# Moving four transfers of a two-layer attention kernel within its loop: image store, image load, last head's stack fills

## The diff under test

The store of the finished image moves from unit 23 to unit 20 of ScalarE's program, and the load of the next image into the same buffer, which waits for that store, from unit 28 to unit 25 of SyncE's program. Both occur in every third group. The four fills of head 3's stack, which stood ahead of unit 0 of every group, now stand in unit 4 (the two from `qk_a`) and in unit 6 (the two from `rel_a`), behind the `next_h` of that unit.

```diff
             with sp.Fori(0, ROUNDS) as i:
                 for s in range(GPR):
                     group, p = i * GPR + s, (s + 1) % 2
-                    place_m_qk(HPG - 1)
-                    place_m_rel(HPG - 1)
                     for u in range(UNITS):
                         c, j = u // HPG, u % HPG
                         if c < CHUNKS - 1:
...
-                        if u == 28 and s % GPI == 0:
+                        if u == 25 and s % GPI == 0:
                             image = 2 * i + s // GPI
                             old = xtok[(s // GPI + 1) % 2]
                             with sp.If(image < B - 1):
...
                         for turned in range(HPG):
                             if u == PLACE_AT[s][turned]:
                                 place_max(turned, p, BODY_NO[s, ("turn", turned)], i)
+                        if u == 4:
+                            place_m_qk(HPG - 1)
+                        if u == 6:
+                            place_m_rel(HPG - 1)
                         for turned in range(HPG - 1):
...
-                if u == 23 and s % GPI == 0:
+                if u == 20 and s % GPI == 0:
                     read(act, BODY_NO[s, ("proj", 2)], i)
                     act.dma_start(o_img[bass.ds((2 * i + s // GPI + B - 1) % B, 1)][0],
                                   xtok[(s // GPI + 1) % 2][:]).then_inc(x_stored, 16)
```

## The program it belongs to

```python
def _L0_conv_ref(x, qkv_w, qkv_b, proj_w, proj_b, rel_pos_h, rel_pos_w):
    ...
    attn = jnp.einsum('bqc,bkc->bqk', q * scale, k)
    Rh = _get_rel(rel_pos_h, h)
    Rw = _get_rel(rel_pos_w, w)
    r_q = q.reshape(b * NH, h, w, HD)
    rel_h = jnp.einsum('bhwc,hkc->bhwk', r_q, Rh)
    rel_w = jnp.einsum('bhwc,wkc->bhwk', r_q, Rw)
    attn = (attn.reshape(b * NH, h, w, h, w) + rel_h[:, :, :, :, None] + rel_w[:, :, :, None, :]).reshape(b * NH, h * w, h * w)
    attn = jax.nn.softmax(attn, axis=-1)
    out = attn @ v
    out = out.reshape(b, NH, h, w, HD).transpose(0, 2, 3, 1, 4).reshape(b, h, w, c)
    return out @ proj_w.T + proj_b
...
x = x + _L0_conv_ref(_gn(x), ...)
x = x + _L1_conv_ref(_gn(x), ...)   # the same attention with the second layer's weights
return x
```

## Where the time went without the edit

| what | before |
| --- | --- |
| median of 3 runs | 4133.16 us (4131.93 to 4139.16) |
| the profiled execution's own time | 4130.51 us |
| its span | 4128.8 us |
| TensorE matmul (PE) busy | 3720.1 us, 90% |
| TensorE weight load (PEld) busy | 1922.5 us, 47% |
| VectorE (DVE) busy | 2662.6 us, 64% |
| ScalarE (ACT) busy | 1888.0 us, 46% |
| GpSimd (POOL) busy | 832.1 us, 20% |
| granted TensorE clock, mean | 0.963 of full speed |
| moved by DMA | 492.31 MB, mean 119 GB/s |

### Profiler output for the unedited kernel

How to read it: one execution, slowest core, us unless ns; L and a number is a source line. 1 busy time by engine, 2 the same in 40 slices (tenths; PEclk the granted TensorE clock), 3 DMA queues, 4 the chain that set the end, 5 groups by cost and what they waited for, 6 DMA issues and landing times.

```text
span 4128.8 us, 79364 instructions
## 1 busy us (share of the span) xinstructions
PE 3720.1 (90%) x24532; PEld 1922.5 (47%) x24532; DVE 2662.6 (64%) x4612; ACT 1888.0 (46%) x3423; POOL 832.1 (20%) x396
## 2 busy tenths in 40 slices
PE   3899999999989998999989999899999999989998
PEld 2444445444444544445445444444445445444544
DVE  4666665666656666666666666666666666656665
ACT  0244444454444444444444444445444544444443
POOL 3122121212211221122112111221122112211221
PEclk7799999999999999999999999999999999999999
DMA  5344543455344444544444344444543454345444
GB/s 135 88 112 112 142 121 104 109 144 131 97 125 123 124 113 117 135 119 106 129 125 123 99 129 125 115 112 125 141 112 104 127 132 125 100 130 127 111 118 102
DMA packets 201853, 492.31 MB, mean 119 GB/s; under 512 B 61029, under 2 KB 102021, under 8 KB 191589
## 3 DMA queue, kind: packets, MB, share of 16 engines
q10 hardware_dynamic: 116012, 329.75, 31.5%
q1 hardware_dynamic: 85376, 156.84, 14.1%
HBM read 202.86 MB, written 193.97 MB: 96 GB/s over the span
## 4 chain that ended last, share of the span: by engine, by line
PE 62%; DVE 9%; DMA 6%; issue 6%; ACT 6%; ACTq 5%; POOL 4%; SPq 2%; POOLq 0%; DVEq 0%
PE ps_u L1033 15%; PE ps_m L997 15%; PE ps_s L1023 12%; PE ps_m L988 9%; DVE mx L768 7%; PE ps_m L951 4%; ACT probs L663 3%; DMA qs<-d_h 3%; PE ps_m L1052 2%; DMA qm<-rel_a 2%; PE ps_m L960 2%; POOL qx L482 2%; POOL rel_b L480 2%; ACTq L563 2%; ACT rel_b L545 1%
## 5 line engine op out<-in xcount | busy, mean ns | idle before, releaser
L768 DVE TENSOR_REDUCE mx<-ps_m 128x1 f32<-128x512 f32 x3136 | 2004.7, 684 | 1151.8 <-PE ps_m L997 1143.6
L663 ACT ACTIVATE probs<-ps_s 128x512 f32<-128x512 f32 x3072 | 1684.0, 599 | 1375.9 <-PE ps_s L1023 961.4
L1023 PE MATMUL ps_s<-qs,ks 128*128 128x512 f32 x3072 | 1290.6, 454 | 148.5 <-ACT probs L663 95.9
L997 PE MATMUL ps_m<-km,qm 80*128 80x512 f32 x3136 | 1229.6, 445 | 103.7 <-ACT rel_b L545 33.2
L1023 PEld LDWEIGHTS ps_s<-qs,ks 128*128 128x128 f32 x3072 | 568.3, 191 | 785.2 <-ACT probs L663 446.1
L1033 PE MATMUL ps_u<-probs,vv 128*32 128x512 f32 x6176 | 851.3, 624 | 27.1 <-DVE att L865 26.2
L997 PEld LDWEIGHTS ps_m<-km,qm 80*128 80x128 f32 x3136 | 584.3, 195 | 617.3 <-DVE mx L768 231.3
L988 PE MATMUL ps_m<-qx,tab 128*128 128x32 bf16 x9600 | 458.0, 206 | 39.9 <-POOL qx L482 34.9
L988 PEld LDWEIGHTS ps_m<-qx,tab 128*128 128x128 bf16 x9600 | 406.8, 105 | 153.5 <-issue 91.5
L480 POOL TENSOR_TENSOR rel_b<-qk,qx 64x1024 f32<-64x1024 f32 x50 | 121.5, 2429 | 1635.7 <-DVE qx L751 1635.7
L493 POOL TENSOR_TENSOR rel_a<-rel_b,zero 128x1024 fp32r<-128x1024 f32 x100 | 189.3, 1893 | 981.7 <-ACT rel_b L545 981.7
(11 more groups left out here) (86 smaller groups left out, 1229.3 us busy)
## 6 DMA issues: line engine op xcount, KB each, us to landing
qm<-rel_a SPq DMA_DIRECT2D x398, 128.0 KB, 3.5
qs<-d_w ACTq DMA_DIRECT2D x196, 256.0 KB
qs<-d_h SPq DMA_DIRECT2D x1344, 32.0 KB
ks<-d_k ACTq DMA_DIRECT2D x98, 384.0 KB
qs<-d_q ACTq DMA_DIRECT2D x98, 384.0 KB
d_q<-qk_a ACTq DMA_DIRECT2D x98, 256.0 KB, 3.4
d_k<-qk_a ACTq DMA_DIRECT2D x98, 256.0 KB, 4.3
d_w<-rel_a ACTq DMA_DIRECT2D x49, 512.0 KB, 3.1
```

The costliest lines, as they stand in the source:

```text
L663: nc.scalar.activation(probs[:, unit % RING, HALF * step:HALF * step + HALF], ps_s[n % BANKS][:], ACT.Exp).then_inc(exp_done, 1)
L768: nc.vector.tensor_reduce(mx[:, j, n // 2, n % 2:n % 2 + 1], bank[no % BANKS][:], AX.X, ALU.max).then_inc(free[no % BANKS], 1)
L997: nc.tensor.matmul(dst[:], qm[0:M_ROWS, j, P * (n // 2):P * (n // 2) + P], km[0:M_ROWS, j, HALF * (n % 2):HALF * (n % 2) + HALF], start=Tr ...
L1023: nc.tensor.matmul(ps_s[n % BANKS][:], ks[p][:, j, P * c:P * c + P], qs[p][:, j, cols], start=True, stop=True).then_inc(scores_ready, 1)
```

## A guess before measuring

TensorE, busy for 90% of the span, was taken to bound the kernel; at most 28.5 + 15.1 = 43.6 us come off, about two thirds expected: 4133 - 29 = 4104 us, 8 times in 10 between 4086 and 4126 us.

## On the chip

Run time went down by 1.1%.

The change made the kernel faster: 4099.8 us (median; 4073.86 to 4102.11) beside 4136.16 us for the kernel before on the same chip (four runs of each), a ratio of 0.9893 (95% interval 0.9848 to 0.9938). The profiled executions span 4098.9 us and 4128.8 us, 29.9 us apart; busy times hardly differ (TensorE 3708.7 us beside 3720.1 us), so 18.5 of the 29.9 us are time in which TensorE idled, and the other 11.4 us are the same 24,532 matmuls done a little faster.

What follows compares the result with a forecast made beforehand.

Steps and rivals of the forecast that it cites:

- the waits on the first stack go: At the next group's start, TensorE's waits for position rows of head 0's stack: 28.5 us in 16 groups, at most, come off.
- moving the last head's fills frees up to 15.1 us of waits for height rows: With head 3's fills in units 4 and 6, nothing stands ahead of the first height row; at most 15.1 us come off.
- height rows would queue behind the moved load or the moved fills: Some height rows of units 5 to 7 and of 26 and 27 now queue behind a fill or the load; not sized separately.
- some of the gain turns into waiting for VectorE: Some of what TensorE gains it will wait for VectorE instead; no unit or separate size given.
- the store might not be done when SyncE reaches the load: At unit 25 SyncE stands still, height rows of units 26 and 27 come late: 16 times 2 us, for 4136 us.
- The third that was taken off in advance: Of at most 43.6 us only about two thirds, 29 us, were expected, for queueing height rows and waits for VectorE.

## Afterwards

### Why the prediction was right in its sum and wrong in its parts

Forecast were 4104 us; measured were 4099.8 us. The main cause was named rightly. A group's work runs in 32 units, and in every third group an image is loaded. Before, the load of the next image (768 KB) stood in SyncE's queue ahead of the position rows of the next group's first stack, those landed 5.84 us after their issue instead of 3.22 us in the groups without a load (medians of 16), and TensorE, which was ready for them, idled 28.5 us in 16 waits. With the load three units earlier they land after 3.10 us and the waits are gone. Moving nothing but the load gave 0.9865 of the time before (0.9839 to 0.9891), some 50 us; putting the load behind the fills of its own unit, without moving it to another unit, gave 0.9866 (0.9837 to 0.9895). In the trace before, hardly a packet of the fills starts while the load's are under way: at most 3 between the 101st and the 900th of its 1,024, in each of the 16 groups. So the order within the queue was what cost the time. This agrees with the Trainium skill, "DMA: Bandwidth & Descriptors", section "Queues, rings and completion order", by which each DMA engine takes a ring's descriptors in the order of the ring: 5.84 us behind the load, 2.95 us ahead of it.

The steps one by one:

- **That the waits on the first stack go: right, but sized at less than half.** The prediction took 28.5 us, the idle time, as the most that could come off there. In the 16 groups behind a load, units 0 to 3 went from 13.37 us to 9.60 us on the mean, which is 60.3 us. The other 31.8 us were TensorE working slowly: in 14 of those 16 groups the granted clock fell to its lower level, 1.2 GHz, beside the wait, in stretches that add up to 61.4 us; at half speed that loses 30.7 us, which fits. The prediction left the clock out without a reason. With the fills alone moved, where the wait stayed, it fell in 10 of 16 groups; in six profiles of kernels without the wait it fell there in none of 96. A group with the wait alone took 11.45 us for those units, one with the wait and a fallen clock 14.87 us, one without either 9.59 us. The waits were 0.9 to 3.1 us long; that they set off the fall is read from where it came and where it didn't. The Trainium skill, "TensorE: Matmul & The Clock Gate", section "HAM oscillation — how this bites in real kernels", describes a kernel in which each wait for a DMA, of some 3 to 5 us, throttles TensorE's clock again so that the work behind it starts slowly. In this case's trace the waits were shorter, mostly under 2.4 us, and the fall came beside 14 of 16 all the same; on how long a wait has to be, the measurement decides.
- **That moving the last head's fills frees up to 15.1 us of waits for height rows (rows of `qs` that hold the next chunk's height bias): wrong.** Of the 15.1 us only 7.8 us lay in unit 4, behind those fills; the moved fills removed these, but 5.6 us lay in unit 14, where nothing was changed, and waits stayed there (9.1 us after). Above all, the fills moved alone made the kernel 1.0022 (1.0005 to 1.004) times as slow. What they free at the start of a group comes back some units later: in the groups that hold an image load, units 0 to 3 got 0.78 us shorter and units 8 to 11 0.59 us longer; over all groups it is 16.4 us less and 16.1 us more. ScalarE's issue of the second transfer of reciprocals, in unit 9, is what got longer: with the fills in units 4 and 6 its 49 issues take 112.5 us instead of 103.3 us, and ScalarE computes during only some 9 us of that. TensorE's waits for ScalarE's exponentials rise from 95.9 us to 110.7 us, 8.3 us of it in units 8 to 11, and its wait for that transfer from 21.4 us to 25.1 us, which is more than the 7.7 us less waiting for height rows (15.1 - 7.4). The rows of that issue, shortest, median and longest ns, before and with the fills alone moved:

```profile
L563 ACTq DMA_DIRECT2D rsum<-rec_b x49: 559/2298/2434, 181.3 to 4110.7; - x49
```

```profile
L565 ACTq DMA_DIRECT2D rsum<-rec_b x49: 559/2377/3040, 183.0 to 4111.5; - x49
```

  The three profiles of kernels with the fills moved agree (issues of 111.4 to 112.5 us, waits for exponentials of 108.5 to 110.7 us), and so do the five with the fills in their old place (103.3 to 105.0 us, and 90.3 to 96.8 us). So the fills' move is what lengthens this issue; in what way the fills in flight do it was not tested.
- **That height rows would queue behind the moved load or the moved fills: hardly.** None was waited for in units 30 and 31, where those issued behind the load are used, and those behind the fills, used in units 9 to 11, cost 0.8 us in all after the change (1.8 us in a second profile).
- **That some of the gain turns into waiting for VectorE: not seen.** The idle time ahead of the maximum pieces' weight loads and matmuls that VectorE ended was 246.4 us before and 244.3 us after. The engine that was waited for more is ScalarE: its exponentials held TensorE's score matmuls for 95.9 us before and 110.4 us after.
- **That the store might not be done when SyncE reaches the load: it was.** It landed in unit 21 after the change, and with the store left in its old unit late in unit 24, at least 2.7 us ahead of the load; load alone (0.9865) and load with store (0.986) took the same time.

That the forecast of 29 us off came near the measured 36 us (4136.16 - 4099.8) is thus luck in part, because two errors offset each other: the load's place was worth some 50 us of the whole time rather than at most 28.5 us, and the fills' move gave nothing or took a little instead of adding to it. The third that was taken off in advance was for waits that hardly came. Run on one chip, the whole change took 4098.73 us and the same change without the fills' move 4086.32 us; the intervals of their ratios to before (0.989 to 0.9934, and 0.9869 to 0.9914) overlap, so the size of that loss is uncertain.

Of the 60.3 us that units 0 to 3 behind a load gained, not all reached the total. Over the whole execution the time at 1.2 GHz hardly changed, 310.4 us before and 307.6 us after, because the clock fell more often in other places. In the profile with the load alone moved, for example, it fell for 54.4 us in unit 24 of the groups behind a load (6.8 us before), and their units 24 to 27 took 14.8 us longer in all.

One thing stays open. In the groups behind a load the clock also falls in unit 10 in some executions: for 34.1 us and 41.0 us in the two profiles of the whole change, 13.7 us before, 3.4 us and none with store and load moved, but 30.7 us with the load alone and 27.3 us with it behind the fills. That may be a part of the spread from run to run; what sets it off was not found.

### What to carry to other kernels

A large transfer that is not needed soon should stand behind the small ones that are, or well ahead of them, where one engine issues both: here the order of one load and the few fills issued in the same unit was worth 1.3%. Price a wait of TensorE by the whole stretch, its length with the wait against its length without, since the granted clock may fall beside it and, as here, cost as much again; then look at the total, since falls can turn up elsewhere. Moving a transfer out of a crowded stretch helps only if the stretch where it goes has room on the issuing engines and queues; run each part of a change by itself before keeping it.

### What was not expected of the hardware

Waits of only 0.9 to 3.1 us in an engine that is otherwise 90% busy came with a fall of the granted clock from 2.4 to 1.2 GHz in 14 of 16 cases (10 of 16 in a second kernel with these waits), and 28.5 us of idling carried 31.8 us of slow work with it. Issuing a transfer can itself hold ScalarE: the first transfer of reciprocals takes 0.56 us to issue, the second, right behind it, 2.3 us (median), at most 2.43 us before and up to 3.04 us with the last head's fills in units 4 and 6.
